# Rebuilding the last stage of an attention and routed feed-forward kernel: heads kept on chip, statistics by token row, digit selection over integer keys

**Profile.** One profiled execution on the slowest core, in us unless ns is written; L12 is line 12 of the kernel. 1 busy time (PEld: TensorE's weight loads), 2 busy tenths in 40 slices (PEclk: granted clock), 3 DMA queues, 4 the chain that ended last, 5 costly groups with the idle time before them and its releaser, 6 DMA issues.

```text
span 665.2 us, 13497 instructions; the slowest of 8 cores (657.9 to 665.2 us)
## 1 busy us (share of the span) xinstructions
PE 586.5 (88%) x5455; PEld 208.6 (31%) x5455; DVE 512.8 (77%) x607; ACT 453.2 (68%) x923; POOL 100.6 (15%) x176
## 2 busy tenths in 40 slices
PE   4999985787988999898999999999999999984992
PEld 1223422332432323232332332233333333332551
DVE  0255667998899999999999999999999743207376
ACT  1255344364676788878888888999889888672361
POOL 8003223211420201020010100010010010013101
PEclk9899986686998999999999999999999989995797
DMA  8900434300011000000000000000000020000001
GB/s 252 311 2 1 77 70 72 61 11 6 6 30 38 2 6 2 5 3 5 2 6 1 3 5 1 2 6 2 1 6 1 2 88 1 2 4 22 0 1 50
DMA packets 11709, 19.48 MB, mean 29 GB/s; under 512 B 2824, under 2 KB 9624, under 8 KB 11520
## 3 DMA queue, kind: packets, MB, share of 16 engines
q1 hardware_dynamic: 11216, 17.90, 10.7%
q10 hardware_dynamic: 432, 0.72, 0.4%
HBM read 14.86 MB, written 3.66 MB: 28 GB/s over the span
## 4 chain that ended last, share of the span: by engine, by line
PE 41%; DVE 40%; ACT 1%; issue 1%; DMA 1%; SPq 0%; POOL 0%; PEldq 0%; DVEq 0%; ACTq 0%
DVE part_max L446 36%; PE out_acc L1321 16%; PE scores L1291 9%; PE max_scores L373 7%; PE hidden_ps L1546 2%; PE y_ps L1557 1%; PE max_scores L379 1%; PE max_scores L393 1%; PE count_ps L1534 1%; ACT probs L1247 1%; DVE final L1734 1%; DVE rotated_then_sums L1668 0%; PE max_scores L249 0%; PE count_ps L1580 0%; DVE image_then_tokens L1662 0%
## 5 line engine op out<-in xcount | busy, mean ns | idle before, releaser
L1247 ACT ACTIVATE probs<-scores 128x512 f32<-128x512 f32 (+5 forms) x784 | 372.3, 538 | 98.3 <-PE scores L1291 89.9
L446 DVE TENSOR_REDUCE part_max<-max_scores 128x2 f32<-128x1024 f32 (+3 forms) x378 | 392.9, 1103 | 20.9 <-PE max_scores L373 12.9
L1321 PE MATMUL out_acc<-probs,v_keys 128*32 128x256 f32 (+3 forms) x2928 | 225.7, 381 | 0.4 <-POOL probs L1189 0.4
L373 PE MATMUL max_scores<-k_rows,q_rows 64*128 64x512 bf16 (+5 forms) x784 | 147.3, 377 | 26.7 <-DVE part_max L446 24.6
L1291 PE MATMUL scores<-q_rows,k_rows 64*128 64x512 bf16 (+5 forms) x784 | 162.0, 361 | 5.1 <-ACT probs L1247 3.9
L1321 PEld LDWEIGHTS out_acc<-probs,v_keys 128*32 128x32 f32 x2928 | 58.1, 109 | 96.7 <-issue 66.6
L1291 PEld LDWEIGHTS scores<-q_rows,k_rows 64*128 64x128 bf16 (+1 forms) x784 | 54.5, 95 | 105.5 <-ACT probs L1247 85.0
L373 PEld LDWEIGHTS max_scores<-k_rows,q_rows 64*128 64x128 bf16 (+1 forms) x784 | 37.7, 95 | 117.4 <-DVE part_max L446 78.6
L1189 POOL TENSOR_SCALAR_AFFINE_SELECT probs<-probs 128x256 f32<-128x256 f32 (+1 forms) x104 | 41.6, 403 | 167.5 <-ACT probs L1247 167.0
L875 DVE TENSOR_TENSOR gated<-gate,image_then_tokens 128x448 f32<-128x448 f32 x36 | 24.2, 715 | 32.2 <-ACT gate L825 28.4
L825 ACT ACTIVATE gate<-max_scores,consts 128x448 f32<-128x448 f32 x36 | 21.1, 633 | 31.5 <-PE max_scores L743 25.4
(11 more groups left out here) (171 smaller groups left out, 337.1 us busy)
## 6 DMA issues: line engine op xcount, KB each, us to landing
image_then_tokens<-in_x SPq DMA_DIRECT2D x4, 754.0 KB, 16.0
image_then_tokens<-in_x SPq DMA_DIRECT2D x4, 580.0 KB, 14.4
q_rows<-q_parts_dram SPq DMA_DIRECT2D x36, 56.0 KB
consts<-in_constants SPq DMA_DIRECT2D x1, 1792.0 KB, 21.8
q_parts_dram<-q_st SPq DMA_DIRECT2D x7, 168.0 KB, 2.7
k_rows<-k_parts_dram SPq DMA_DIRECT2D x36, 28.0 KB
rotated_then_sums<-heads_dram SPq DMA_DIRECT2D x7, 112.0 KB
normed_then_heads<-heads_dram SPq DMA_DIRECT2D x7, 112.0 KB
```

The lines of the kernel that those rows point to most:

```text
L373: last = nc.tensor.matmul(x.max_scores[to:to + m, n % M_RING, v, 0:keys], x.q_rows[half(v), g, p, q0:q0 + m], x.k_rows[half(v), g, k0:k0 + ...
L446: nc.vector.tensor_reduce(x.part_max[0:m, u % 2, i, :, p, c], x.max_scores[0:m, n % M_RING, :, 0:keys], AX_X, ALU.max).then_inc(x.max_used, 1)
L1247: nc.scalar.activation(probs[0:keys, k % P_RING, s, o:width[t]], scores[0:keys, n % S_RING, o:width[t]], ACT.Exp, scale=float(HD) ** -0.5) ...
L1321: last = nc.tensor.matmul(out_acc[VW * s:VW * s + VW, lo:hi], v_keys[0:keys, g, j, v], probs[0:keys, k % P_RING, s, lo:hi], start=(j == 0 ...
```

**Starting point.**

| what | value |
|---|---|
| median of the timed runs | 666.66 us |
| the profiled execution, its own time | 666.98 us |
| its span on the slowest core | 665.2 us |
| busy: TensorE, VectorE, ScalarE, GpSimd | 88%, 77%, 68%, 15% |
| VectorE reciprocal of 128x448 behind the square roots (L1662) | 4, mean 2946 ns |
| GpSimd product of two 128x448 operands (L1636) | 3, mean 1133 ns |
| VectorE comparison of 112x480 flags and their reduction (L1700, L1702) | 658 and 652 ns |
| TensorE's granted clock, 597 to 604 us and 604 to 613 us | 0.56 and 0.50 |
| the same, 620 to 625, 625 to 632, and 654 to 665 us | 1.00, 0.51, 0.59 |

**Task.**

```python
h = h + attn(layernorm(h))                 # 8 heads, 4 key/value heads, HD = 8, causal, rotary; then @ Wo.T
x = layernorm(h)
weights = x @ wr + br                      # one router weight a token
_, idx = top_k(weights, k=S // 2)          # 1632; ties go to the lower index
sel_idx = idx[:, :k - 1]
y = (gelu(x[sel_idx] @ w1 + b1) @ w2 + b2) * weights[sel_idx][..., None]
h = h + (zeros.at[sel_idx].set(y) + x)
```

**Modification.** The last unit (four heads of the last 448 queries) is not stored. The finish block takes its sums from the accumulator copy by products with the identity, inverts them as 112 rows by 16, spreads them back with products, and projects the normalised heads with the weights `wo_last` into the same PSUM tile as the part projected by the end of the attention stage. The other three tiles are normalised in the attention stage by GpSimd with a power of -0.5, and their router products stand in TensorE's last steps there. The last tile's variance is taken as 112 rows by 8. The selection splits a weight's bits in two halves of 16, maps them to ordered fractions, and does 8 rounds of 4 bits; flags are bfloat16 and TensorE sums them in groups of 8 columns, with no sign round and no reduction ahead of the product. The first feed-forward product uses 64 rows of weights instead of 128 with zeros in half of them. ScalarE takes over some of the scaling and GpSimd's adds at the end go to VectorE. Projection, centring and variance of the first three tiles start 26 steps before the end instead of 20, every 4 steps instead of 3.

```diff
-SIDE_STEPS = 20
+SIDE_STEPS, SIDE_EVERY = 26, 4
...
@@ attention: SyncE
-        transfers += [(place[u + 1] + SEND_AFTER, 1, u) for u in range(NU)]
+        transfers += [(place[u + 1] + SEND_AFTER, 1, u) for u in range(NU - 1)]
+        transfers += [(place[NU - 2] + SEND_AFTER + 1, 2, 0), (place[NU - 1] + SEND_AFTER + 1, 2, 1)]
...
@@ attention: VectorE
                 copy_variance(CTILES - 2)
+                normalise_heads(CTILES - 1)
@@ attention: GpSimd
+                def normalise_tile(m):
+
+                    pool.wait_ge(var_copied, m + 1)
+                    nc.gpsimd.tensor_tensor(deviation[:, m], deviation[:, m], last.exponent[:].to_broadcast([P, CT]),
+                                            ALU.pow).then_inc(last.powered, 1)
+                    pool.wait_ge(last.powered, m + 1)
+                    nc.gpsimd.tensor_tensor(deviation[:, m], centred[:, m], deviation[:, m], ALU.mult).then_inc(last.normed_ready, 1)
...
+                    if k == LAST_DIAGONAL:
+                        for m in range(CTILES - 1):
+                            normalise_tile(m)
+                        pool.wait_ge(last.normed_ready, 1)
+                        nc.gpsimd.tensor_tensor(h2[:, 0], deviation[:, 0], h2[:, 0], ALU.add).then_inc(last.total_ready, 1)
@@ attention: TensorE
+                    if k >= len(STEPS) - 2:
+                        route(k - (len(STEPS) - 2))
...
+                route(CTILES - 2)
                 outputs(len(STEPS) - 1, 0)
...
+                pe.wait_ge(attn_ready, CTILES)
+                nc.tensor.matmul(last_proj_ps, const("wo"), attn[:, CTILES - 1], start=True, stop=False,
+                                 skip_group_check=True).then_inc(last.last_part_ready, 1)
+def route_products(nc, router_ps, normed, m, weights):
+
+    for j in range(RUN):
+        at = (m * RUN + j) * HALVES
+        last = nc.tensor.matmul(router_ps[:, at:at + HALVES], normed[:, j:CT:RUN], weights, start=True, stop=True)
+    return last
@@ the order of finish
-PLAN = [("route", 0, 0), ("project", 3, 0), ("centre", 3, 0), ("variance", 3, 0), ("first", 0, 0), ("route", 1, 0),
-        ("first", 0, 1), ("route", 2, 0), ("route", 3, 0)]
-CHUNKS = [("second", 0, 0), ("first", 1, 0), ("first", 1, 1), ("turn", 0, 0), ("second", 1, 0), ("turn", 0, 1),
-          ("first", 2, 0), ("turn", 1, 0), ("first", 2, 1), ("turn", 1, 1), ("second", 2, 0), ("turn", 2, 0),
-          ("first", 3, 0), ("turn", 2, 1), ("first", 3, 1), ("turn", 3, 0), ("second", 3, 0), ("turn", 3, 1)]
+LEAD_IN = [("sums", 3, 0), ("spread_sums", 3, 0), ("first", 0, 0), ("project", 3, 0), ("turn", 0, 0), ("centre", 3, 0), ("first", 0, 1),
+           ("variance", 3, 0), ("raw", 3, 0), ("first", 1, 0), ("spread", 3, 0), ("second", 0, 0)]
+BETWEEN = [[("first", 1, 1), ("turn", 0, 1)], [("turn", 1, 0), ("first", 2, 0)], [("second", 1, 0)], [("first", 2, 1), ("turn", 1, 1)],
+           [("second", 2, 0)], [("turn", 2, 0), ("first", 3, 0)], [("turn", 2, 1), ("first", 3, 1)], [("turn", 3, 0)],
+           [("second", 3, 0), ("turn", 3, 1)]]
@@ finish: TensorE
-                        nc.tensor.matmul(hidden_ps[:, n % 2, 0:CT], const("ff_w1")[:, a:a + P],
-                                         normed[:, m * CT:(m + 1) * CT], start=True, stop=True).then_inc(hidden_ready, 1)
+                        nc.tensor.matmul(hidden_ps[:, n % HIDDEN_RING, 0:CT], const("ff_w1")[C * e:C * (e + 1), part * P:(part + 1) * P],
+                                         normed[C * e:C * (e + 1), m], start=True, stop=True).then_inc(hidden_ready, 1)
...
+                for n in range(ROUNDS):
                     pe.wait_ge(counted, n + 1)
+                    for g in range(COLS // COUNT_GROUP):
+                        last_product = nc.tensor.matmul(count_ps, ones[:], flags[:, :, g * COUNT_GROUP:(g + 1) * COUNT_GROUP],
+                                                        start=(g == 0), stop=(g == COLS // COUNT_GROUP - 1))
+                    last_product.then_inc(summed, 1)
+                    for kind, m, part in BETWEEN[n]:
+                        do[kind](m, part)
@@ finish: VectorE, a round
-                    link(nc.vector.tensor_tensor(trial[:, 0:ways], steps_sb[:, n, 0:ways], level[:].to_broadcast([ROWS, ways]),
-                                                 ALU.bitwise_or))
-                    link(nc.vector.tensor_tensor(way_flags[:, 0:ways], v[:, None, :].to_broadcast([ROWS, ways, COLS]),
-                                                 trial[:, 0:ways].bitcast(F32)[:, :, None].to_broadcast([ROWS, ways, COLS]), ALU.is_ge))
-                    nc.vector.tensor_reduce(count[:, 0:ways], way_flags[:, 0:ways], AX_X, ALU.add).then_inc(counted, 1)
-                    dve.wait_ge(summed, n + 2)
-                    link(nc.vector.tensor_scalar(kept[:, 0:ways], count_ps[:, 0:ways], wanted[:], 0.0, ALU.is_ge, ALU.add,
-                                                 accum_out=digit[:]))
-                    link(nc.vector.tensor_scalar(step[:], digit[:], float(1 << shift), None, ALU.mult))
-                    link(nc.vector.tensor_tensor(level[:], level[:], step[:], ALU.bitwise_or))
+                    nc.vector.tensor_tensor(flags[:], key[:, None, :].to_broadcast([ROWS, WAYS, COLS]),
+                                            ways[:, :, None].to_broadcast([ROWS, WAYS, COLS]), ALU.is_ge).then_inc(counted, 1)
+                    if n == 1:
+                        normalise()
+                    link(nc.vector.tensor_scalar(scaled_key[:], key[:], float(1 << DIGIT), None, ALU.mult))
+                    dve.wait_ge(summed, n + 1)
+                    link(nc.vector.tensor_reduce(count[:], count_ps, AX_X, ALU.add))
+                    link(nc.vector.tensor_scalar(kept[:], count[:], float(TOP), 0.0, ALU.is_ge, ALU.add, accum_out=digit[:]))
+                    if n + 1 < ROUNDS:
+                        link(nc.vector.tensor_scalar(key[:], scaled_key[:], digit[:], None, ALU.subtract))
```

More of the change, by code:

```diff
@@ L86 @@
 PLACES = ROWS * STRIPS * RUN
-BITS, DIGIT = 31, 4
-DIGITS = [(max(0, top - DIGIT), min(DIGIT, top)) for top in range(BITS, 0, -DIGIT)]
+DIGIT, KEY_HALF = 4, 16
+ROUNDS = 2 * KEY_HALF // DIGIT
 WAYS = (1 << DIGIT) - 1
+COUNT_GROUP = 8
+HIGH_BITS, LOW_BITS = 0x7FFF0000, 0xFFFF
 FF = 4 * C
 LEAST = -3e38
-CHUNKS_A_ROUND = 2
 SPOTS = 4
@@ L912, in _, with load_heads, __init__, sbuf @@
                     take_low(nc, pool, split, m)
[L915 to L924, removed]
+def load_heads(sp, m, e, heads, first, count, heads_out, attn, sums, heads_loaded):
+    at = strip_tokens(m, e)[0] + first
+    rows = slice(C * e + HD * heads.start, C * e + HD * heads.stop)
+    n = heads.stop - heads.start
+    sp.dma_start(sums[rows, m, first:first + count],
+                 heads_out[heads, HD:HD + 1, at:at + count].to_broadcast([n, HD, count])).then_inc(heads_loaded[m], 16)
+    sp.dma_start(attn[rows, m, first:first + count], heads_out[heads, 0:HD, at:at + count]).then_inc(heads_loaded[m], 16)
+LAST_FROM = Q_BEGIN[QT - 1] - strip_tokens(CTILES - 1, 0)[0]
+LAST_RING = (NU - 1) % O_RING
+class Last:
+    def __init__(self, nc, ctx):
+        def sbuf(name, shape, dt=F32):
+            return ctx.enter_context(nc.sbuf_tensor(name, shape, dt))
+        def sem(name):
+            return ctx.enter_context(nc.semaphore(name))
+        self.exponent = sbuf("minus_half", [P, 1])
+        self.exponent_set = sem("minus_half_set")
+        self.powered = sem("deviations_inverted")
+        self.normed_ready = sem("first_normed_ready")
+        self.total_ready = sem("total_ready")
+        self.router_ready = sem("router_ready")
+        self.last_part_ready = sem("last_tile_first_projection_ready")
 def attention(nc, split, maxima, normed, q_rows, k_rows, v_keys, masks_sb, heads_out, attn, sums, heads_loaded, attn_ready,
-              o_stored, pads_set, consts, h0, h2, centred, deviation, square, out_sb):
+              o_stored, pads_set, consts, h0, h2, centred, deviation, square, out_sb, last):
     def const(name):
@@ L1111, in _ @@
                     nc.vector.tensor_tensor(attn[:, m], attn[:, m], sums[:, m], ALU.mult).then_inc(attn_ready, 1)
+                for m in range(CTILES - 1):
+                    normalise_heads(m)
                 def residual(m):
@@ L1459, in finish @@
[L1459 to L1471, removed]
@@ new lines, in finish @@
+        heads_ready = sem("last_heads_ready")
+        proj_ready = sem("last_projection_ready")
+        h2_ready = sem("last_h2_ready")
+        centred = sem("last_centred")
+        copied = sem("last_centred_copied")
+        squared = sem("last_squared")
+        var_ready = sem("last_variance_ready")
+        var_read = sem("last_variance_read")
+        rstd_ready = sem("last_rstd_ready")
+        rstd_widened = sem("last_rstd_widened")
+        raw_ready = sem("last_router_products_ready")
@@ L1479, in finish @@
         y_ready = sem("y3_ready")
+        y_copied = sem("y3_copied")
```

(192 more changed lines are left out.)

306 lines of the change are left out of this document (150 added, 156 removed).

**Predicted.** The chain after the last attention product was taken to set the end. 666.7 - 15.5 - 3 - 1.6 + 5 gave 651 us, called 650 for some overlap of 64-row products; range 641 to 661.

**After the run.** Run time went up by 26.7%.

The kernel became slower by more than a quarter: 845.29 us, the median of 4 runs (843.88 to 846.24), beside 666.82 us for the kernel before (4 runs, 665.97 to 669.12). The ratio is 1.267, 95% interval 1.263 to 1.271. The profiled execution has a span of 843.8 us on its slowest core and the cores lie within 5 us of each other. Of the runs of the kernel before that were made beside the experiments, one fell in a slower state, in which the cores of one die show a lower granted clock (674.74 us), and the ratios given there leave it out.

A forecast was written before the change was run, and what follows sets the result against it.

The forecast's parts named there:

- Where the change acts: Stage after the last attention product: one chain from the last heads' copy at 596.5 us to 665.2 us sets the end.
- The powers: Attention stage, GpSimd: three new powers, unpriced by any row, with about 27 us before the last diagonal masks.
- strongest way to slower: GpSimd's powers at 15 times a 1.13 us multiply end 25 to 30 us late; TensorE waits, about 680 us; slower 0.06.
- The stretch up to the first digit: Lead-in, 597 to 632.5 us: no DMA round trip, fewer reciprocals and router products; 20 us for 35.5, 15.5 saved.
- The digit rounds: Digit rounds, 24 us: shorter vector steps, about 18 us of TensorE work stays, 64-row products counted as before; 3 saved.
- The output: From the scaling of chosen tokens to the end: 8.6 us becomes about 7, 1.6 saved.
- Given back in the attention stage: 24 router products and a projection move into the attention stage, where TensorE is full: plus 5 us.

**Why the prediction was wrong.**

The main cause of the measured outcome is one operation. The change takes the inverse deviations of three tiles with GpSimd's power, and each power of 128x448 elements takes 71.7 us. They stand in GpSimd's queue ahead of the masks of the last diagonal attention steps, TensorE waits 191.1 us for the first mask behind them, and the kernel goes from 666.8 to 845.3 us. With products in place of the three powers, which gives other values but changes nothing else, it took 653.2 us; with one power and two products 705.9 us; with Sqrt on ScalarE and a reciprocal on VectorE instead 659.1 us.

The prediction was 650 us, faster. Point by point:

- **Where the change acts: right.** It said that the stage after the last attention product sets the end and that the change shortens it. From the copy of the last heads to the end it went from 68.7 to 51.6 us even in the slow kernel.
- **The powers: the step that failed.** It said that GpSimd's three powers had about 27 us before the last masks, had no row for their price, and left them out of the sum. As the strongest way to slower it took 15 times the 1.13 us of a product, 680 us, with a chance of 0.06 for slower. The mechanism was the one that came (late powers, late masks, a waiting TensorE), but the sum put it at nothing, which holds only if a power costs no more than about 8 products, 9 us, so that three fit into the gap. It measured 63 products. Three of them are 215 us of work in a gap of 28 us (in the kernel with products in their place, from the first of these at 561.7 us to the first mask at 589.7 us). An operation without a price, on an engine that stands ahead of the critical one, was given a small chance because it was unknown and not because a row bore it out.
- **The stretch up to the first digit: right in kind, too large.** It said that heads kept on chip, short vector steps and fewer products would save 15.5 us between the last heads and the first digit. In the kernel with products in place of the powers it was 11.1 us (25.0 for 36.1). It had hoped for the full clock in part of this stretch; TensorE's granted clock was 0.67 in the last 21 us of it, and the products queued ahead of the first count, among them 3.19 us for a second feed-forward product that took 1.65 us later on at the full clock, stood in the chain to the first digit. What the clock alone cost was not measured.
- **The digit rounds: too small.** It said 3 us; the stretch from the first digit to the scaling went from 24.1 to 18.2 us, 5.8 saved. It saw no price for float32 products on 64 rows and counted them as before. Four of their instructions, which make two products, took 1.00 us at the full clock where four on 128 rows took 1.61, and 1.80 for 3.04 where the clock was low. Five such groups stand in the rounds: 5 x 0.61 makes 3.1 of the 5.8 us, an estimate. Another part of the saving is that the last second feed-forward product with its copy and its turning, 3.1 us in the old chain ahead of the step on ties, now starts behind that step's products. Together they are more than the 5.8 us, and no run separates them, nor what the shorter vector steps gave. The two halves of such a pair overlap: in one group of the kernel with products they start 7 ns apart, where the instructions on 128 rows follow each other at 376 ns. The Trainium skill, in "TensorE: Matmul & The Clock Gate", Part 3 on packing small matmuls, says that products on different row groups run concurrently; the trace agrees, with a factor of 1.6 for two.

  The price did stand in the trace of the kernel before, in its gate stage near the start, where the granted clock was 1.00 from 60 to 70 us: 1.02 us for the same four instructions on 64 rows, first start to last end (1.75 us for four on 128 rows by the same measure).

```profile
62.23 1.02 PE L743 MATMUL max_scores<-h,consts 64*128 64x448 f32 x4
```

- **The output: right.** It said 1.6 us saved; 1.5 were measured.
- **Given back in the attention stage: right in kind.** It said 5 us for the router products and a projection put into TensorE's last steps. In the kernel with products in place of the powers the last heads were copied 3.8 us later than before.

So with products in place of the three powers the kernel took 653 us where the prediction said 650, within its range of 641 to 661. That it lies so near is in part luck: the stretch up to the first digit gave 4.4 us less than forecast, the digit rounds 2.8 us more. (The terms of the sum add up to 651.6 us; it gave 651.) What made the prediction wrong is one missing term, larger than all the others together.

**What to carry to other kernels.**

Before an operation moves to another engine, find a duration for just that operation on just that engine; where no row has one, a factor of 60 is as open as a factor of 2, and the range has to say so or the operation has to be timed by itself. Look for such a row in the whole trace and by shape, not only in the stage at hand: the products on 64 rows had one more than 500 us earlier. A slow engine with an almost empty queue is no free room if anything that the critical engine needs stands behind the new work in the same queue. When a large change comes out slow, look first for a slice in which every engine but one is idle, and exchange that one engine's operation alone: here that left 653.2 us, 1.8% below the kernel before, and showed that the rest of the change saves time.

**What the runs showed of the hardware.**

- A tensor-by-tensor power on GpSimd took 71.7 us for 128x448 float32 and 1.65 us for 112x8: from these two sizes, 0.159 us more for each element of a partition. The whole 128x448 product took 1.13 us, and 0.93 us with the power's own operands. Three powers took 71.72 to 71.75 us, with VectorE idle or lightly loaded. The Trainium skill, in "GPSIMD Engine Reference", section 4.1 on engine selection, puts elementwise operations of two inputs at about twice VectorE's time. The product agrees with that, 1.13 us against 0.62 us on VectorE for 128x448; the power took 116 times the latter.
- Two float32 products of 64 rows on different halves of the array ran 1.6 times as fast as two of 128 rows: 1.00 against 1.61 us for the four instructions that they make, at a granted clock of 1.00, and 1.80 against 3.04 us at a low one.
- TensorE's granted clock was 1.00 before a stop of 3.94 us, 0.51 in the 7 us behind it, and 1.00 again in the stretch from 590 us. Behind the stop of 191.1 us it was 0.50 up to 800 us and 0.64 from there to 820 us.
